# Adding the query term of a chunked recurrence inside the PSUM accumulation, and reading it out on ScalarE

### What does this kernel compute?

```python
def step(S, x):
    qt, kt, vt, bt, gt = x
    S = S * jnp.exp(gt)[..., None, None]
    kv = jnp.einsum('bhk,ebhkv->ebhv', kt, S)
    delta = (vt[None] - kv) * bt[..., None]
    S = S + kt[None, :, :, :, None] * delta[..., None, :]
    ot = jnp.einsum('bhk,ebhkv->ebhv', qt * scale, S)
    return (S, ot)
_, o = jax.lax.scan(step, S0, xs)
core = jnp.einsum('ble,eblhv->blhv', w_full, o)   # sum over experts
```

### What was edited?

qsum is no longer added on VectorE. TensorE first multiplies it with a 128x128 identity into the bank (from_queries), and attend accumulates on top. ScalarE copies the sum to osb (output_ready), in an order with its other copies that is partly later than VectorE's was, and takes over the wait for the store of osb. TensorE takes over the waits for qsum and for the bank. The waits of GpSimd for the output, and of ScalarE for q_sum and o_mm, fall away; those orders now follow from others.

```diff
@@ gpsimd: sum_queries
                 pool.wait_ge(S[f"qs_ok{hh}"], c + 1)
-                if not (isinstance(c, int) and c < 2):
-                    pool.wait_ge(S[f"o_ok{hh}"], c - 1)
@@ scalar
-            def queries_back(c, q, hh, n):
+            def queries_back(c, q, hh):
 
                 act.wait_ge(S[f"ks_mm{hh}"], c * 2 + 2)
-                if n >= 2:
-                    act.wait_ge(S["q_sum"], c * 4 + (2 * hh - 6))
@@
-            def update_back(c, q, hh, n):
+            def update_back(c, q, hh):
 
                 act.wait_ge(S[f"up_ok{hh}"], c + 1)
+                nc.scalar.activation(usb[q][:, hh * 256:(hh + 1) * 256], psum[:, 4 * hh + 2, 0:256], ACT.Copy).then_inc(S[f"u_ok{hh}"], 1)
+
+            def output_ready(c, q, hh):
+
+                act.wait_ge(S[f"o_mm{hh}"], c + 1)
+                nc.scalar.activation(osb[q][:, hh * 64:(hh + 1) * 64], psum[:, 4 * hh + 3, 0:64], ACT.Copy).then_inc(S[f"o_ok{hh}"], 1)
+
+            def chunk(c, q, n, stored, more=True):
+
+                if n >= 1:
+                    update_back(c - 1, 1 - q, 1)
                 if n >= 2:
-                    act.wait_ge(S[f"o_mm{hh}"], c - 1)
-                nc.scalar.activation(usb[q][:, hh * 256:(hh + 1) * 256], psum[:, 4 * hh + 2, 0:256], ACT.Copy).then_inc(S[f"u_ok{hh}"], 1)
-
-            def chunk(c, q, n, more=True):
-
+                    output_ready(c - 2, q, 1)
+                queries_back(c, q, 0)
                 if n >= 1:
-                    update_back(c - 1, 1 - q, 1, n - 1)
-                queries_back(c, q, 0, n)
-                if n >= 1 and more:
-                    stage_next(c, q)
-                update_back(c, q, 0, n)
-                queries_back(c, q, 1, n)
+                    if more:
+                        stage_next(c, q)
+                    if stored is not None:
+                        act.wait_ge(S[f"o_st{1 - q}"], stored)
+                    output_ready(c - 1, 1 - q, 0)
+                update_back(c, q, 0)
+                queries_back(c, q, 1)
@@ tensor
-            def attend(c, r, i, hh, first):
+            def from_queries(c, r, hh, first):
+
+                if not first:
+                    pe.wait_ge(S[f"o_ok{hh}"], c)
+                pe.wait_ge(S["q_sum"], c * 4 + (2 * hh + 2))
+                nc.tensor.matmul(psum[:, 4 * hh + 3, 0:64], ident[:, :], qsum[r % 2][:, hh * 64:hh * 64 + 64], start=True, stop=False,
+                                 skip_group_check=True)
+
+            def attend(c, r, i, hh):
@@
-                if not first:
-                    pe.wait_ge(S[f"o_ok{hh}"], c)
@@
-                                             start=(e == 0), stop=(e == X - 1), skip_group_check=True)
+                                             start=False, stop=(e == X - 1), skip_group_check=True)
@@ chunk of tensor
                     add_to_state(b, rb, ib, 1)
-                    attend(b, rb, ib, 0, b0)
+                    from_queries(b, rb, 0, b0)
+                    attend(b, rb, ib, 0)
@@
-                    attend(b, rb, ib, 1, b0)
+                    from_queries(b, rb, 1, b0)
+                    attend(b, rb, ib, 1)
@@ vector
-            def output(c, q, hh, stored):
-
-                v.wait_ge(S[f"o_mm{hh}"], c + 1)
-                v.wait_ge(S["q_sum"], c * 4 + (2 * hh + 2))
-                if stored is not None:
-                    v.wait_ge(S[f"o_st{q}"], stored)
-                nc.vector.tensor_tensor(osb[q][:, hh * 64:(hh + 1) * 64], psum[:, 4 * hh + 3, 0:64], qsum[q][:, hh * 64:(hh + 1) * 64], ALU.add)\
-                    .then_inc(S[f"o_ok{hh}"], 1)
@@ chunk of vector
                     new_state(c - 1, 1)
-                    output(c - 1, q, 0, stored)
@@
                 new_state(c, 0)
-                if not first:
-                    output(c - 1, q, 1, None)
                 update(c, 1)
```

More of the change, by code:

```diff
@@ L481, in _ @@
             decay_state(1, 0)
[L483 to L491, removed]
-                for q in (1, 0):
-                    chunk(i * 2 + (2 - q), q)
+            with pool.Fori(0, NC // 2 - 1) as i:
+                for q in (1, 0):
+                    c = i * 2 + (2 - q)
+                    sum_queries(c, q, 0)
+                    decay_state(c, 1)
+                    sum_queries(c, q, 1)
+                    decay_state(c + 1, 0)
             for hh in range(2):
@@ L690, in _ @@
             for c in range(4):
-                chunk(c, c % 2, c)
+                chunk(c, c % 2, c, None if c < 3 else 64)
             with act.Fori(2, NC // 2 - 1) as i:
                 for q in range(2):
-                    chunk(i * 2 + q, q, 4)
+                    chunk(i * 2 + q, q, 4, i * 64 + (64 * q - 64))
             for q in range(2):
-                chunk(NC - 2 + q, q, 4, q == 0)
-            update_back(NC - 1, 1, 1, 4)
+                chunk(NC - 2 + q, q, 4, 32 * NC + (64 * q - 128), q == 0)
+            update_back(NC - 1, 1, 1)
+            output_ready(NC - 2, 0, 1)
+            act.wait_ge(S["o_st1"], 64 * (NC // 2 - 1))
+            for hh in range(2):
+                output_ready(NC - 1, 1, hh)
             def core_back(t):
@@ L1009, in _ @@
             for hh in range(2):
-                attend(NC - 1, 3, NC // 4 - 1, hh, False)
+                from_queries(NC - 1, 3, hh, False)
+                attend(NC - 1, 3, NC // 4 - 1, hh)
             def core_T(t):
@@ L1378, in new_state @@
                                         psum[:, 4 * hh:4 * hh + 2, 256:512], ALU.add).then_inc(S[f"s_ok{hh}"], 1)
-            def output(c, q, hh, stored):
-                v.wait_ge(S[f"o_mm{hh}"], c + 1)
-                v.wait_ge(S["q_sum"], c * 4 + (2 * hh + 2))
-                if stored is not None:
-                    v.wait_ge(S[f"o_st{q}"], stored)
-                nc.vector.tensor_tensor(osb[q][:, hh * 64:(hh + 1) * 64], psum[:, 4 * hh + 3, 0:64], qsum[q][:, hh * 64:(hh + 1) * 64], ALU.add)\
-                    .then_inc(S[f"o_ok{hh}"], 1)
             def chunk(i, r, first):
[L1390 to L1394, removed]
+                c = i * 4 + r
                 residual(c, r, i, 0)
@@ L1410, in _ @@
                     chunk(i, r, False)
-            output(NC - 1, 1, 0, 64 * (NC // 2 - 1))
-            output(NC - 1, 1, 1, None)
             st.n = base4 + 2 * NC
```

### What does the profiler show before the change?

One profiled execution on the slowest core, in us unless ns is written; L12 is line 12 of the kernel. 1 busy time (PEld: TensorE's weight loads), 2 busy tenths in 40 slices (PEclk: granted clock), 3 DMA queues, 4 the chain that ended last, 5 costly groups with the idle time before them and its releaser, 6 DMA issues. The chain is left out here.

```text
span 1369.9 us, 26240 instructions
## 1 busy us (share of the span) xinstructions
PE 1173.0 (86%) x7702; PEld 540.5 (39%) x7702; DVE 864.6 (63%) x1580; ACT 499.6 (36%) x1131; POOL 528.2 (39%) x666
## 2 busy tenths in 40 slices
PE   6899999999999869999999997687990088888878
PEld 3333333333333224444444544354440055555544
DVE  4465666656666400554554575688999967777776
ACT  1154455555545401122222234555110045555531
POOL 1277777777777400000000000454221056666620
PEclk9999999999999879999999999777995589999999
DMA  5488888888888441200000314377214043444411
GB/s 186 152 255 257 260 271 255 255 263 270 256 258 276 140 184 57 67 0 0 1 0 4 119 40 66 86 171 172 62 39 130 0 128 70 94 83 82 83 39 67
DMA packets 214505, 178.07 MB, mean 130 GB/s; under 512 B 159935, under 2 KB 175551, under 8 KB 214434
## 3 DMA queue, kind: packets, MB, share of 16 engines
q1 hardware_dynamic: 187266, 90.38, 24.0%
q0 software_dynamic: 25920, 84.96, 20.1%
q10 hardware_dynamic: 1248, 1.91, 0.4%
HBM read 147.91 MB, written 26.64 MB: 127 GB/s over the span
## 5 line engine op out<-in xcount | busy, mean ns | idle before, releaser
L428 POOL DMA_INDIRECT arena<-P_scratch,arena x324 | 309.4, 955 | 112.1 <-issue 83.8
L754 PE MATMUL psum<-arena 128*128 128x512 f32 x648 | 309.1, 616 | 21.6 <-DVE arena L1115 15.1
L1115 DVE TENSOR_TENSOR arena<-psum,arena 128x512 f32<-128x512 f32 x324 | 215.3, 688 | 97.0 <-DMA arena<-P_scratch,arena 48.9
L527 ACT ACTIVATE arena<-arena 128x512 f32<-128x512 f32 x324 | 201.8, 630 | 201.7 <-DVE arena L1115 198.4
L754 PEld LDWEIGHTS psum<-arena 128*128 128x128 f32 x648 | 114.0, 191 | 219.2 <-DVE arena L1115 114.1
L434 POOL MEMSET accT<- 128x512 f32 x1 | 0.5, 525 | 296.5 <-DVE xt L1185 296.5
L937 PE MATMUL psum<-accT,arena 64*32 64x256 f32 x1280 | 55.9, 398 | 68.6 <-DVEq L1347 66.9
L823 PE MATMUL psum<-arena 128*128 128x512 f32 x240 | 108.0, 593 | 0.6 <-ACT arena L546 0.6
L828 PE MATMUL psum<-arena,hT 128*128 128x512 f32 x240 | 107.9, 592 | 0.0
L461 POOL TENSOR_TENSOR arena<-accT,arena 128x512 f32<-128x512 f32 x79 | 82.3, 1042 | 50.4 <-issue 50.4
L666 ACT ACTIVATE accT<-psum,arena 128x64 f32<-128x64 f32 x320 | 74.1, 314 | 54.7 <-PE psum L937 54.7
(11 more groups left out here) (208 smaller groups left out, 1680.5 us busy)
## 6 DMA issues: line engine op xcount, KB each, us to landing
arena<-ea_T SPq DMA_DIRECT2D x27, 768.0 KB, 6.1
arena<-P_scratch,arena POOLq DMA_INDIRECT x324, 3.9
L_scratch<-arena SPq DMA_DIRECT2D x40, 128.0 KB, 2.3
A_scratch<-arena SPq DMA_DIRECT2D x40, 128.0 KB, 1.7
arena<-KV_scratch SPq DMA_DIRECT2D x20, 256.0 KB, 3.1
accT<-X_scratch SPq DMA_DIRECT2D x80, 64.0 KB, 2.0
accT<-A_scratch SPq DMA_DIRECT2D x80, 64.0 KB, 2.6
arena<-wih_T SPq DMA_DIRECT2D x1, 3072.0 KB
```

What stands on the lines that cost most here:

```text
L428: nc.gpsimd.indirect_dma_start(pg[:, k % PGN, :], None, P_dram, bass.IndirectOffsetOnAxis(ap=srci[:, k:k + 1], axis=0)).then_inc(landed[k ...
L527: nc.scalar.activation(rl[:, k % RLN, :], pg[:, k % PGN, :], ACT.Relu).then_inc(S["relu_ok"], 1)
L754: nc.tensor.matmul(psum[:, k % RB, :], ea[:, k // LAST % 2, (k % LAST) * TP:(k % LAST + 1) * TP], a["w1e"], start=True, stop=True).then_in ...
L1115: nc.vector.tensor_tensor(pg[:, slot, :], psum[:, k % RB, :], pg[:, slot, :], ALU.add)\
```

### How long did it take before?

| | |
|---|---|
| time, median of 3 runs | 1371.32 us (1368.31 to 1371.85) |
| the profiled execution's own time | 1371.85 us |
| its span in the trace | 1369.9 us |
| TensorE matmul busy | 1173.0 us, 86% |
| VectorE busy | 864.6 us, 63% |
| GpSimd busy | 528.2 us, 39% |
| ScalarE busy | 499.6 us, 36% |
| recurrence, first to last output on VectorE | 1105.4 to 1317.9 us |

### What happened to the run time?

New time over old: 1.0081, so slower.

The kernel with the change takes 1380.82 us (median of 4 runs, 1379.79 to 1383.12) against 1370.17 us before (1368.31 to 1371.85): 1.0081 times as long, 95% interval 1.0059 to 1.0101, or 10.65 us more. In the profiled executions the recurrence, from its first group of attend on TensorE to its last, went from 212.9 us (1104.36 to 1317.21) to 223.2 us (1104.67 to 1327.89). The stages ahead of it and behind it are the same to within about 1 us, so the loss lies in the recurrence.

The account below looks back on a forecast made before the run. The prediction took SyncE's queue, 2.64 us a half, as the floor, with TensorE's halves just above it: +1 to +9 us, plus 0 to 3 for later stores, likeliest +5, giving 1376 us, range 1369 to 1388.

Parts of the forecast that it names:

- Before, SyncE's queue sets the pace, 2.64 us a half: Recurrence over 40 chunks: SyncE's back-to-back stores and loads take 10.4 to 10.65 us per chunk pair, about 2.64 a half.
- The floor of the queue stays, so the recurrence can't get much shorter: SyncE's queue in the recurrence: the change issues the same DMAs, so the floor of about 2.64 us a half stays.
- VectorE's 17.9 us of adds and 16.4 us of idle are worth nothing: VectorE's output adds: the idle, 12.3 us of it for stores, is the queue's pace showing, and those waits move to ScalarE.
- The identity matmul costs 0.15 to 0.25 us a half: TensorE, between adding to the state and the next solve: 0.11 us from transposes, 0.15 to 0.25 with the tile switch.
- The sum, halves of 2.65 to 2.75 us against the queue's 2.64: TensorE's halves, 2.5 us undisturbed, come out just above the queue's pace: 80 x 0.01 to 0.11, +1 to +9 us.
- A later release of stores adds 0 to 3 us: ScalarE releases output stores up to half a chunk later, eating most of the queue's backlog: another 0 to 3 us.
- The way to the other side, freed VectorE slots and 4 us less: Start and disturbed halves run 0.05 us faster each, 80 x 0.05 = 4 us, for 1366 us; needs slack in the queue.

### Why was the prediction right in direction and range, and half the size?

The main cause of the measured 10.65 us (1.0081, 1.0059 to 1.0101) is the 128x128 identity matmul on TensorE, once for each of 80 halves, in the path from adding to the state to the next solve. With it taken out of the change, all else kept, the kernel took 1368.43 us against 1369.6 before (0.9995); with it alone added to the kernel before it took 1384.91 us (1.0106).

1. *Before, SyncE's queue sets the pace, 2.64 us a half.* Right, with the pace read a little low. The queue waited for nothing that the trace shows from 1130 to 1300 us, and about one half in four was stretched from 2.5 us to 3.1 or more. The forecast took 10.4 to 10.65 us for a pair of chunks, which are the shorter of its spacings: bursts of stores start at 1165.79, 1176.25, 1187.15, 1197.80, 1208.68, 1219.08 and 1229.96 us, 10.7 us apart in the mean, or 2.67 a half. With half of the output stores left out, the steady mean half fell from 2.674 to 2.532 us and the time from 1369.6 to 1363.86 us.

2. *The floor of the queue stays, so the recurrence can't get much shorter.* Right: without the identity matmul, VectorE is rid of its add and ScalarE reads out, and the time does not move.

3. *VectorE's 17.9 us of adds and 16.4 us of idle are worth nothing.* Right, by the same run: while the queue sets the pace, the wait for stores is that pace seen from VectorE. Once TensorE set it, such a wait was seen to cost: with the identity matmul and VectorE still reading out, one wait of 2.23 us for a store was followed by a stop of TensorE and a lower clock, and the first 13 halves took 41.10 us against 37.18 with ScalarE reading out (one execution of each).

4. *The identity matmul costs 0.15 to 0.25 us a half.* This step failed, and it is the main reason why the forecast of 5 us was half of the 10.65 measured. The start of the identity matmul and that of the group behind it lie 0.37 us apart (1187.35 to 1187.72 us). The price was taken from transposes, 0.11 us each with full weights. But the 80 transposes of that line have 80 rows in the trace, one each, while 80 float32 identity matmuls have 160 rows, two each. Issued twice, the second one adds 0.22 to 0.23 us, that is 2 x 0.11: the price of a row was right, the count was not. The other 0.14 us is paid once a half, between the small tiles and the full array; the forecast had allowed 0.04 to 0.14 for it. In two tiles of 64x64, the shape of the group behind it, the same work took 0.16 us and the kernel 1370.7 us (1.0009). The Trainium skill, in "TensorE: Matmul & The Clock Gate", section "LDWEIGHTS (loading the stationary operand)", gives a weight load's time in ns as its columns divided by 1.2. By that, 128 columns are an estimated 107 ns and two loads 213. The trace agrees in the spacing, 0.11 us for each row in the run with the matmul issued twice, though one load's own row lasts 0.19 us. In "TensorEngine Tiling (Array Packing)", section "Key Properties", the Trainium skill says that a change of tiling mode drains the engine; the 0.14 us paid once agrees, though no run here parts a drain from a load that can't be hidden.

5. *The sum, halves of 2.65 to 2.75 us against the queue's 2.64.* Too low by step 4: free halves went from 2.50 to 2.865 us, and the mean from 2.674 to 2.865. Counted by the starts of attend, the recurrence has 77 halves in its loop. The last 64 took 171.2 us before (1143.77 to 1314.96) and 183.4 after (1141.85 to 1325.21), 12.2 more. The first 13 took 39.4 us before (1104.36 to 1143.77) and 37.2 after (1104.67 to 1141.85), 2.2 less, though at the steady paces they would have taken 34.8 and 37.2: the kernel before lost 4.6 us there and the kernel after nothing. With 0.4 us more at the end, 12.2 - 2.2 + 0.4 = 10.4 is what the recurrence grew by. That the loss came out at 10.65 and not at the 77 x 0.191 = 14.7 us of the steady paces is a piece of luck for the forecast, which had no term for it. The stretch near the start, before the change and after it:

```profile
1105.00:1145.00 40.00, 34.94 (x754) 21.12 (x760) 27.72 (x67) 18.77 (x73) 23.66 (x41) 0.96 0.36 69
```

```profile
1105.00:1145.00 40.00, 38.18 (x819) 24.45 (x816) 26.66 (x57) 21.10 (x92) 24.71 (x42) 1.00 0.37 71
```

The columns after the window are its length, then busy us and rows of TensorE, its weight loads, VectorE, ScalarE and GpSimd, TensorE's granted clock, the DMA share and GB/s. In the kernel before TensorE stopped four times there, for 0.37, 1.62, 0.53 and 1.28 us with no wait shown, and its granted clock was 0.50 (1.2 GHz) from 1121 to 1124 us; in the kernel after it never stopped so. What causes the stops was not tested.

6. *A later release of stores adds 0 to 3 us.* It added nothing: with half of the stores left out of the kernel after, the time stayed at 1380.67 us. SyncE's queue had become the one that waits, 9.0 us from 1130 to 1300 us.

7. *The way to the other side, freed VectorE slots and 4 us less.* It did not occur; it needed slack in the queue, and there was none.

That only 10.65 us of 80 x 0.37 = 30 us appear is no saving of work on VectorE or ScalarE. Before the change TensorE waited for the store queue for 0.17 us in the mean half (2.674 - 2.50), and the first part of the new work filled that, 77 x 0.17 = 13 us; another 4.6 us is what the kernel before lost near its start. A second identity matmul in each half had no such cushion and cost 17.3 us, nearly its full 80 x 0.225 = 18.

### What carries over to other kernels?

Where two limits stand close together, price the work added to one by its distance to the other: here the store queue took 10.7 us and TensorE 10.0 us for four halves, so a matmul of 0.16 us was free and one of 0.37 us was not. Take the price of a matmul from rows of the same kind (count the rows for each call: a float32 matmul had two, a transpose one), and in a chain of small tiles try the added one in the tile shape of its neighbours. Moving an add off an engine that only waits for somebody else's queue buys nothing as long as that queue sets the pace.

### What did the runs show of the hardware that was not expected?

A full-size 128x128 float32 matmul on 64 columns between groups of small tiles held TensorE for 0.37 us, one more behind it only 0.22 us, and two of 64x64 in its place 0.16 us together. With half of the stores left out of the kernel before, a stop of TensorE of 2.10 us near the start of the recurrence, with no wait shown, was followed by a granted clock of 0.50 (1.2 GHz, from 1142 to 1143 us) and by matmul groups at about half their pace (from_state's 13 rows in 1.07 us against 16 in 0.67), so that one half took 5.95 us instead of 2.5. Such stops go with the kernel's code and not with one execution: the kernel before has four, and with half of its stores, where TensorE's instructions are the same, it has them again at the same four instructions (0.37, 1.62, 0.53 and 1.28 us; 0.73, 1.90, 0.54 and 2.10 us). The kernel after has none, with all stores or with half. A change to the code can thus move several us near the start of a loop that have nothing to do with what it does in the steady part.
